# Attention steps of a transformer block on one core, taken in groups of two with four V products in a row

### Which function is being tuned?

```python
h = layernorm(x) * (1 + ca) + sa                     # x: 4 x 1024 x 128
qkv = h @ W_qkv + b_qkv                              # 16 heads, d = 64
scores = Q @ K.T / 8                                 # per head, 1024 x 1024
out = softmax(scores) @ V                            # 1024 x 64 per head
x = x + ga * (out @ W_fc + b_fc)
h = layernorm(x) * (1 + cb) + sb
x = x + gb * top2_of_4_experts(h)                    # router, 4 small MLPs
```

### Which lines change?

Steps go in groups of two. In a group TensorE does one pass of maxima, the scores of two steps (`ps_s` has two places now, four banks), a second pass of maxima, and then the four V products of the two steps of the preceding group. A unit may stand ahead of the V products and another behind them. Rows of maxima and sums, four units before, become two units `rs` of both, so that there are ten units; all use one bank, `ps_w`, and each waits until the unit ahead of it has been read. `ps_o` has one bank: ScalarE copies it to `Oraw` when a chunk is complete, and GpSimd, no longer VectorE, multiplies by the reciprocal sums `R` after the third addition of a later chunk. The minimum of two halves of the maxima becomes a reduction of one operand. The order of the loads is adapted.

```diff
+        Oraw = sb("Oraw", [P, 2, 512])
         O = sb("O", [P, 512])
         NMH = sb("NMH", [P, 2, 2, 2, 4])
...
-        ps_s = psum("ps_s", [P, 2, 512])
+        ps_s = psum("ps_s", [P, 2, 2, 512])
         ps_mx = psum("ps_mx", [P, 2, 512])
-        ps_o = psum("ps_o", [P, 2, 512])
-        ps_w2 = psum("ps_w2", [P, 2, 512])
+        ps_o = psum("ps_o", [P, 512])[:, :]
+        ps_w = psum("ps_w", [P, 512])[:, :]
...
-        UNITS = {0: ("k", 1, 0), 1: ("k", 1, 1), 2: ("sums", -1, 1), 3: ("q", 1, 0), 4: ("fc", -1, 0),
-                 6: ("rows", 0, 1), 7: ("v", 1, 0), 8: ("q", 1, 1), 9: ("fc", -1, 1),
-                 10: ("sums", 0, 0), 11: ("v", 1, 1), 14: ("rows", 1, 0)}
-        NORM = {7: (-1, 1), 15: (0, 0)}
+        UNITS = {(0, 0): ("k", 1, 0), (0, 1): ("k", 1, 1), (1, 1): ("q", 1, 0), (2, 1): ("rs", 0, 1),
+                 (3, 0): ("fc", -1, 0), (3, 1): ("v", 1, 0), (4, 1): ("v", 1, 1), (5, 1): ("q", 1, 1),
+                 (6, 1): ("rs", 1, 0), (7, 1): ("fc", -1, 1)}
         LAST_ON_POOL = 6
+        NORM_AT = 3
         ORDER = sorted(UNITS)
...
+                        if t == NORM_AT and has(n - 1):
+                            normalise(n - 1, ch)
+            def normalise(m, ch):
+                pool.wait_ge(o_copied, 2 * m + ch + 1)
+                pool.wait_ge(r_in[ch], 32 * (m + 1))
+                wait(pool, fc_mm, 2 * m + ch)
+                G.tensor_tensor(O[:, :], Oraw[:, ch, :], R[:, ch, :], ALU.mult).then_inc(o_norm, 1)
...
+            def copy_o(m, ch):
+                act.wait_ge(pv_done, 16 * m + 8 * ch + 8)
+                wait(act, o_norm, 2 * m + ch - 1)
+                A.activation(Oraw[:, ch, :], ps_o, ACT.Copy).then_inc(o_copied, 1)
+            def unit_here(n, u, where):
+                x = unit_at(n, where)
+                if x:
+                    unit(x[0], x[1], unit_u(where, u), x[2], ps_w)
             def pair(n, u):
-                for s in range(16):
-                    ch, t = divmod(s, 8)
-                    chunk = 2 * n + ch
-                    wait(act, pv_done, 16 * n + s - 7)
-                    wait(act, added, 7 * (chunk - 1) + max(t, 1))
-                    act.wait_ge(scored, 16 * n + s + 1)
-                    A.activation(PR[:, t, :, :], ps_s[:, :, :], ACT.Exp, scale=SCALE).then_inc(exp_done, 1)
-                    x = unit_at(n, s)
-                    if x:
-                        unit(x[0], x[1], unit_u(s, u), x[2], ps_w2[:, ORDER.index(s) % 2, :])
-                    if s == 10 and has(n + 2):
+                for j in range(8):
+                    for s in (2 * j, 2 * j + 1):
+                        ch, t = divmod(s, 8)
+                        chunk = 2 * n + ch
+                        wait(act, pv_done, 16 * n + s - 7)
+                        wait(act, added, 7 * (chunk - 1) + max(t, 1))
+                        act.wait_ge(scored, 16 * n + s + 1)
+                        A.activation(PR[:, t, :, :], ps_s[:, s % 2, :, :], ACT.Exp, scale=SCALE).then_inc(exp_done, 1)
+                    unit_here(n, u, (j, 0))
+                    if j == 0 and has(n - 1):
+                        copy_o(n - 1, 1)
+                    if j == 4:
+                        copy_o(n, 0)
+                    unit_here(n, u, (j, 1))
+                    if j == 5 and has(n + 2):
                         split_w(n + 2, u)
...
-                    D.tensor_tensor(NMT[:, ch, :, 0:4], NMH[:, ch, 0, :, :], NMH[:, ch, 1, :, :], ALU.min).then_inc(mx_both, 1)
+                    D.tensor_reduce(NMT[:, ch, :, 0:4], NMH[:, ch, :, :, :].rearrange("p k h i -> p h i k"), AX, ALU.min).then_inc(mx_both, 1)
...
                     wait(dve, r_in[ch], 32 * m)
-                    D.reciprocal(RS[:, ch, :], ps_w[:, 0:P]).then_inc(recip, 1)
+                    wait(dve, o_norm, 2 * m + ch - 1)
+                    D.reciprocal(RS[:, ch, :], ps_w[:, P:2 * P]).then_inc(recip, 1)
+                elif kind == "rs":
+                    if has(m - 1):
+                        dve.wait_ge(sums_mm, 2 * m + ch - 1)
+                    if has(m):
+                        unit("rows", m, u, ch, ps_w)
+                    if has(m - 1):
+                        unit("sums", m - 1, u, ch, ps_w)
...
+            def maxima(n, s):
+                d, ch, i, kc = place(s)
+                if has(n + d):
+                    reduce_max(n + d, ch, i, kc, 16 * n + s + LEAD + 1)
+            def unit_here(n, u, where):
+                x = unit_at(n, where)
+                if x:
+                    unit(x[0], x[1], unit_u(where, u), x[2], ps_w)
             def pair(n, u):
-                for s in range(16):
-                    d, ch, i, kc = place(s)
-                    if has(n + d):
-                        reduce_max(n + d, ch, i, kc, 16 * n + s + LEAD + 1)
-                    x = unit_at(n, s)
-                    if x:
-                        unit(x[0], x[1], unit_u(s, u), x[2], ps_w2[:, ORDER.index(s) % 2, :])
-                    if s in NORM and has(n + NORM[s][0]):
-                        normalise(n + NORM[s][0], NORM[s][1])
-                    if s == 10 and has(n + 2):
+                for j in range(8):
+                    maxima(n, 2 * j)
+                    if j > 0:
+                        unit_here(n, u, (j - 1, 1))
+                    elif has(n - 1):
+                        unit_here(n - 1, 1 - u, (7, 1))
+                    maxima(n, 2 * j + 1)
+                    unit_here(n, u, (j, 0))
+                    if j == 6 and has(n + 2):
                         split_w(n + 2, u)
...
+                elif kind == "rs":
+                    if has(m):
+                        pe.wait_ge(mx_both, 2 * m + ch + 1)
+                        unit("rows", m, u, ch, ps_w)
+                    if has(m - 1):
+                        unit("sums", m - 1, u, ch, ps_w)
...
-                wait(pe, exp_done, 16 * n + s)
+                wait(pe, exp_done, 16 * n + s - 1)
+                bank = ps_s[:, s % 2, :, :]
                 for h in range(2):
-                    T.matmul(ps_s[:, h, :], KH[half(h), u, k], QH[half(h), u, q], start=True, stop=False)
+                    T.matmul(bank[:, h, :], KH[half(h), u, k], QH[half(h), u, q], start=True, stop=False)
                 for h in range(2):
-                    T.matmul(ps_s[:, h, :], KH[half(h), u, k], QL[half(h), u, q], start=False, stop=False)
+                    T.matmul(bank[:, h, :], KH[half(h), u, k], QL[half(h), u, q], start=False, stop=False)
                 for h in range(2):
-                    T.matmul(ps_s[:, h, :], KL[half(h), u, k], QH[half(h), u, q], start=False, stop=False)
+                    T.matmul(bank[:, h, :], KL[half(h), u, k], QH[half(h), u, q], start=False, stop=False)
                 for h in range(2):
-                    last = T.matmul(ps_s[:, h, :], onesr[half(h), :], NR[half(h), ch, :], start=False, stop=True)
+                    last = T.matmul(bank[:, h, :], onesr[half(h), :], NR[half(h), ch, :], start=False, stop=True)
                 last.then_inc(scored, 1)
...
-                    wait(pe, o_norm, 2 * n + ch - 1)
+                    wait(pe, o_copied, 2 * n + ch)
                     pe.wait_ge(v_copied, 2 * n + 2)
                 for h in range(2):
-                    last = T.matmul(ps_o[half(h), ch, :], V[:, u, t, half(h)], PR[:, t, h, :], start=(t == 0), stop=(t == 7))
+                    last = T.matmul(ps_o[half(h), :], V[:, u, t, half(h)], PR[:, t, h, :], start=(t == 0), stop=(t == 7))
                 last.then_inc(pv_done, 1)
...
+            def maxima(n, u, s):
+                d, ch, i, kc = place(s)
+                if has(n + d):
+                    max_pass(n + d, u if d == 0 else 1 - u, ch, i, kc, 16 * n + s + LEAD)
+            def unit_here(n, u, where):
+                x = unit_at(n, where)
+                if x:
+                    before = unit_before(n, where)
+                    if before:
+                        freed(*before)
+                    unit(x[0], x[1], unit_u(where, u), x[2], ps_w)
             def pair(n, u):
-                for s in range(16):
-                    d, ch, i, kc = place(s)
-                    scores(n, u, s)
-                    if has(n + d):
-                        max_pass(n + d, u if d == 0 else 1 - u, ch, i, kc, 16 * n + s + LEAD)
-                    v_of_last_step(n, u, s)
-                    x = unit_at(n, s)
-                    if x:
-                        k = ORDER.index(s) - 2
-                        before = unit_at(n, ORDER[k]) if k >= 0 else has(n - 1) and unit_at(n - 1, ORDER[k])
-                        if before:
-                            freed(*before)
-                        if x[0] == "rows":
-                            pe.wait_ge(mx_both, 2 * x[1] + x[2] + 1)
-                        unit(x[0], x[1], unit_u(s, u), x[2], ps_w2[:, ORDER.index(s) % 2, :])
+                for j in range(8):
+                    maxima(n, u, 2 * j)
+                    scores(n, u, 2 * j)
```

(146 more changed lines are left out.)

### What did one profiled run look like?

The page is one execution under the profiler, slowest core; times in us unless marked ns, Lnnn a source line. Parts: engine busy times, 40 slices in busy tenths (PEclk is TensorE's granted clock), DMA queues, the critical chain, the costliest instruction groups (busy, mean ns, idle before and its releaser), DMA issues. The chain is left out here.

```text
span 1845.2 us, 30953 instructions
## 1 busy us (share of the span) xinstructions
PE 1731.9 (94%) x10507; PEld 897.3 (49%) x10507; DVE 1267.8 (69%) x1983; ACT 817.7 (44%) x1112; POOL 1134.7 (61%) x520
## 2 busy tenths in 40 slices
PE   4899999999999999999999999999999999856986
PEld 3444444444444444444444444444444444344876
DVE  5677666667666666666666666666666666387877
ACT  3344444444444444444444444444444444226864
POOL 3376666666666766666666667666666667520134
PEclk8899999999999999999999999999999999967999
DMA  2000000000000000000000000000000000110100
GB/s 87 18 28 30 30 29 29 28 20 29 29 29 29 29 29 29 29 29 19 21 29 29 27 29 29 29 29 29 29 29 21 27 29 14 48 39 23 41 24 29
DMA packets 66887, 54.19 MB, mean 29 GB/s; under 512 B 4734, under 2 KB 61083, under 8 KB 66843
## 3 DMA queue, kind: packets, MB, share of 16 engines
q1 hardware_dynamic: 66688, 53.63, 9.0%
q10 hardware_dynamic: 154, 0.03, 0.0%
HBM read 31.35 MB, written 2.36 MB: 18 GB/s over the span
## 5 line engine op out<-in xcount | busy, mean ns | idle before, releaser
L533 POOL TENSOR_TENSOR ACC<-ACC,PR 128x1024 f32<-128x1024 f32 x382 | 910.4, 2383 | 232.4 <-ACT PR L576 223.5
L576 ACT ACTIVATE PR<-ps_s 128x1024 f32<-128x1024 f32 x512 | 524.4, 1024 | 667.9 <-PE ps_s L768 666.7
L600 DVE TENSOR_REDUCE NMH<-ps_mx 128x2 f32<-128x1024 f32 x508 | 620.4, 1221 | 219.6 <-PE ps_mx L748 219.6
L778 PE MATMUL ps_o<-PR,V 128*64 128x512 f32 x2048 | 552.3, 618 | 0.2 <-ACT PR L576 0.2
L533 POOL TENSOR_TENSOR ACC<-PR 128x1024 f32<-128x1024 f32 x64 | 152.1, 2377 | 263.8 <-ACT PR L576 263.8
L762 PE MATMUL ps_s<-QH,KH 64*128 64x512 f32 x1024 | 257.0, 498 | 1.3 <-ACT PR L576 1.2
L762 PEld LDWEIGHTS ps_s<-QH,KH 64*128 64x128 f32 x1024 | 95.6, 183 | 233.9 <-ACT PR L576 109.6
L748 PE MATMUL ps_mx<-KH,QH 64*128 64x512 f32 x1016 | 203.5, 394 | 4.0 <-DVE NMH L600 4.0
L764 PE MATMUL ps_s<-QL,KH 64*128 64x512 f32 x1024 | 204.2, 393 | 0.0
L766 PE MATMUL ps_s<-QH,KL 64*128 64x512 f32 x1024 | 203.9, 392 | 0.0
L768 PE MATMUL ps_s<-NR,onesr 64*128 64x512 f32 x1024 | 203.5, 392 | 0.0
(11 more groups left out here) (191 smaller groups left out, 1729.5 us busy)
## 6 DMA issues: line engine op xcount, KB each, us to landing
hcur<-hT SPq DMA_DIRECT2D x32, 512.0 KB, 3.4
R<-rs_dram SPq DMA_DIRECT2D x128, 128.0 KB, 3.0
Wraw<-in_L_attn_W_qkv SPq DMA_DIRECT2D x32, 192.0 KB, 2.6
x<-in_L_attn_X SPq DMA_DIRECT2D x4, 512.0 KB, 5.4
Wfc<-in_L_attn_W_fc SPq DMA_DIRECT2D x32, 64.0 KB, 1.7
hT<-in_L_attn_X SPq DMA_DIRECT2D x4, 512.0 KB, 6.3
out<-e_res SPq DMA_DIRECT2D x7, 256.0 KB, 2.3
e_hTs<-hT_hi SPq DMA_DIRECT2D x6, 256.0 KB, 2.3
```

The lines of the kernel that those rows point to most:

```text
L533: G.tensor_tensor(ACC[:, ch, :, :], a, PR[:, t, :, :], ALU.add).then_inc(added, 1)
L576: A.activation(PR[:, t, :, :], ps_s[:, :, :], ACT.Exp, scale=SCALE).then_inc(exp_done, 1)
L600: D.tensor_reduce(NMH[:, ch, kc, :, i], banks[:, :, :], AX, ALU.max, negate=True).then_inc(mx_red, 1)
L778: last = T.matmul(ps_o[half(h), ch, :], V[:, u, t, half(h)], PR[:, t, h, :], start=(t == 0), stop=(t == 7))
```

### What were the times without the change?

| what | value |
| --- | --- |
| time, median of 3 runs | 1843.11 us (1842.6 to 1849.11) |
| profiled execution | 1846.92 us, its span 1845.2 us |
| PE busy over the span | 1731.9 us (94%), 10507 instructions |
| DVE, POOL, ACT busy | 1267.8 (69%), 1134.7 (61%), 817.7 us (44%) |
| stretch 500 to 1000 us: PE, DVE, POOL, ACT busy | 495.86, 341.05, 343.97, 216.69 us; TensorE clock granted 1.00 |
| same stretch, PE idle before the product with NMT (L720) | 4.1 us in 20 waits, on the DVE operation of L605 |
| same stretch, mean of one DVE operation | L600 1221 ns, L605 2116, L611 751, L620 675, L629 688, L636 681 |
| mean of one operation, exp on ACT (L576), addition on POOL (L533) | 1024 ns, 2383 ns |

### What happened to the run time?

The kernel now needs 4.2% less time.

| | time, median | ratio to before |
| --- | --- | --- |
| before | 1846.11 us (4 runs, 1842.6 to 1850.45) | |
| after | 1769.47 us (4 runs, 1764.99 to 1770.24) | 0.9579 (0.9548 to 0.9609) |

The change saves 76.6 us. The page after has PE busy for 1631.5 us of a span of 1767.0 us, DVE 1134.6, POOL 1211.2 and ACT 829.0 us. TensorE still bounds the stage: from 500 to 1000 us it is busy for 488.69 us at a granted clock of 1.00, and POOL, next to it, for 389.81 us. From the first V product to the last there were 1532.4 us before (70.3 to 1602.7) and there are 1446.6 us now (78.4 to 1525.0).

A forecast was written before the change was run, and what follows sets the result against it. TensorE was taken to bound the attention stage (busy 495.86 us from 500 to 1000 us). Savings of 72 to 107 us, plus 27 (units 13, minimum 14), less 27 for fc, taken as 78, gave 1765 us, range 1735 to 1805.

The forecast's parts named there:

- The mechanism: TensorE's queue in the attention stage: same products, fewer changes of product shape, less the waits the change puts there.
- short waits: A few short TensorE waits assumed left over, so 78 us saved was taken from a sum of 72 to 107.
- The price of a change of shape: TensorE, a step's two changes: 0.28 to 0.42 us; one pair dropped in each of 256 groups saves 72 to 107 us.
- The low bound: 72 us saved, from 0.28 us of changes in a step of 2.38 us, counting 0.23 us for each V pass.
- The rows and the small minimum: The small minimum of 2116 ns on VectorE loses the TensorE wait it causes, some 14 us in all.
- Two units fewer: Two units dropped for each pair of heads on TensorE, 64 x 0.21 = 13 us saved.
- The wait before fc: Group 3: fc unit waits for VectorE's maximum, mask and reciprocal, 0.8 us for each of 32 pairs, 27 us lost.
- No other unit would wait: Units other than fc find the one bank already read; O's copy and multiplication lie on engines with room.
- The rival, GpSimd and the bank holding everything up: Most units wait some 0.3 us for the bank, GpSimd delays exp: over 100 us, 1860 us; chance of slower 0.06.
- The sum: 72 to 107 us saved, plus 27, less 27 for fc; taken as 78 us.

### Why was the prediction right, and where its terms were off?

The forecast was 1765 us, 1735 to 1805, a saving of 78 us; the change took 1769.47 us and saved 76.6. The mechanism was right. That the two savings agree to 1.4 us is in part luck, as the forecast had taken about 12 us off the middle of its sum for short waits that did not come, and about 5 us were lost at the start of the stage, which it had not foreseen.

**The main cause.** The gain comes from TensorE changing less often between shapes of product. A score or maximum product uses 64 rows of the array for each head, a V product 64 columns for each head. Within a shape the starts are 0.23 us apart and the weights of the next product are loaded during the one before; at a change, load and product have the same start, and it comes 0.31 to 0.34 us behind the last one. Two steps with four such entries took 4.76 us, and a group with two takes 4.36 us. Putting V products back between the scores in half of the groups cost 42.4 us for 128 groups, 0.33 us each (1779.27 us for 1736.9; both kernels are the changed one with the fc unit one group later, and in both TensorE waits under 3 us in the whole stage). For the 256 groups that is 85 us by this run, and 97 to 102 us by the rows of the traces. With V put back in all groups and everything else of the change kept, the time was 1893.99 us, above the 1846.11 us of before: the rest of the change does not pay for itself. 65.1 us of that time are waits, most of them for VectorE, that this order brings; they are told below.

The type of the operands changes too, as the scores and the projections of K and Q are fp32r and the V products fp32. No run varied the type alone, but the rows speak for the shape: from a projection of Q to the maxima behind it only the shape changes, and the start is 0.32 us behind the last pass and the next one 0.33 us later (721.11, 721.43, 721.76). Behind a V product of before that second step was 0.34 us.

**The price of a change of shape.** The prediction gave 72 to 107 us, from 0.28 us for a step's two changes by the gaps it could see, and from 0.42 us by what a unit takes over its passes. The measured 0.33 to 0.40 us lie between. The low bound took 0.23 us for a pass of V, too much: four V products in a row take 1.87 us and a separate pair 1.01, so the second pair takes 0.86 us, four passes of 0.215, and an entry into V hides 0.15 us and not 0.08.

**The rows and the small minimum.** Forecast 14 us, measured 15.8 us with this edit alone in the kernel before. That it is worth the same within the new order was not tried. There the four V products stand between the maxima and the rows as well.

**Two units fewer.** Forecast 13 us, at 0.21 us for each unit dropped. By the rows it is less. Before, the rows took 0.39 us and the sums 0.57 us, start to start, and the unit of both now takes 0.83 us (725.79 to 726.62): 0.13 us for each of 64, 8 us. No run isolated it.

**The wait before fc.** Forecast 0.8 us for each of 32 pairs of heads, written as 27 us (the product is 26): maximum, mask and reciprocal would hold the bank until 3.3 us into group 3 and TensorE would come at 2.5 us. The trace shows 28.5 us, and with fc moved one group later the time fell by 32.6 us, to 1736.9 us. In the trace of the changed kernel the reciprocal ends 3.2 us into the group and the unit starts at 3.6. The reading was right in place and size. It needed only durations of VectorE's operations and the order of the queue.

**No other unit would wait.** Inside the stage that was so but for one wait of 2.6 us before a pass of maxima, and it was not so at its start. There TensorE waited 1.42 us before the third pass of maxima and 1.56 us before the second K unit, and behind the second wait it went back to the lower of its two clock levels (1.2 and 2.4 GHz) for some 3 us. From 70 to 77 us the mean granted clock was 0.74, where before it was 1.00; TensorE had been busy for 4.25 of the 7 us from 62 to 69 us, and for 5.67 before. From 74.53 to 77.62 us seven products take 3.09 us, start to start, where rows at the higher level give 1.71 us (0.33 and six times 0.23), so the clock costs 1.4 us. The first V product comes at 78.4 instead of 70.3 us, but not all of these 8 us are lost: eight score products, two passes of maxima and the second K unit now stand ahead of it, an estimated 3.2 us at the higher level by the same rows, and this work is only moved. The losses are 3.0 us of waits, 1.4 us of clock and perhaps the 0.8 us by which the stage's first rows unit already came later (61.81 for 60.98 us): 4 to 5 us.

**The rival, GpSimd and the bank holding everything up.** It did not come. GpSimd's work rose from 343.97 to 389.81 of 500 us, but no engine waited for its multiplication of O from 80 to 1525 us.

**The sum.** 85 to 102 for the changes of shape, 16 for the minimum, 8 for the merged units, less 28.5 to 32.6 for fc and less 4 to 5 at the start make 71 to 94 us; measured 76.6. Two terms have no run of their own in the new order: the 16 us are those of the kernel before, and the 8 us are read from rows.

**What the prediction did not see.** The block of four V products also hides VectorE. With only two of them between the second maxima and the rows, TensorE waited 40.1 us for the minimum and 19.1 us for the low part of K, which the changed order does not. The prediction had named the waits to fear but not that the grouping itself keeps them off.

### What carries over to other kernels?

Where products that split the array by rows alternate with products that split it by columns, count the changes and not only the products: a pair of them, there and back, cost 0.33 to 0.40 us here, which no busy share shows. What has to be paid for a group is a second place for the results that another engine drains. Put a unit that needs a late result of the same group behind the longest block of products. When several users share one bank, write down for each how long the reader holds it; moving one user by one group was worth 32.6 us.

### What did the runs show of the hardware?

A minimum of two operands in SBUF with 8 elements a partition took 2.1 us on VectorE while GpSimd added two tiles, and 0.17 us as a reduction of one operand. DVE and POOL of before, first at the start of the stage, where GpSimd is idle for the 29.91 us before 71.31, and then in the middle:

```profile
60.76 0.17 DVE L605 TENSOR_TENSOR NMT<-NMH 128x8 f32<-128x8 f32 x1
...
710.12 2.10 DVE L605 TENSOR_TENSOR NMT<-NMH 128x8 f32<-128x8 f32 x1
```

```profile
71.31 2.40 POOL L533 TENSOR_TENSOR ACC<-PR 128x1024 f32<-128x1024 f32 x1 [29.91 <-ACT PR L576]
...
709.81 4.85 POOL L533 TENSOR_TENSOR ACC<-ACC,PR 128x1024 f32<-128x1024 f32 x2 [1.06 <-ACT PR L576]
```

The same two-operand minimum took 0.17 us while GpSimd was idle, so the form is not slow by itself. The later one ends at 712.22 us, where the first of the two additions, at 709.81 and half of 4.85 us, ends too; the next two, which end at 736.58 and 760.50 us, also end with an addition. The Trainium skill, "SBUF — State Buffer", section "Who interferes with whom", states that a VectorE instruction with two inputs from SBUF contends with a GpSimd instruction that reads SBUF, and that one with at most one such input outside the two-port modes does not. The traces agree with it in both halves: beside a GpSimd addition the two-operand form took 2116 ns in the mean, and the reduction 171 ns. The subtraction for the low part of the weights, still of the two-operand form, went from 652 to 1124 ns in its mean from 500 to 1000 us; the change had moved it to a place where GpSimd adds (at 703.15 us it takes 2.19 us for two, beside additions from 702.60 on). No engine waited for it inside the stage.
